# Attention with image keys: the normalised rows turned by a transposing DMA instead of TensorE

**Profiler page.** The page is one execution under the profiler, slowest core; times in us unless marked ns, Lnnn a source line. Parts: engine busy times, 40 slices in busy tenths (PEclk is TensorE's granted clock), DMA queues, the critical chain, the costliest instruction groups (busy, mean ns, idle before and its releaser), DMA issues.

```text
span 890.8 us, 25667 instructions
## 1 busy us (share of the span) xinstructions
PE 773.2 (87%) x8509; PEld 656.0 (74%) x8509; DVE 756.5 (85%) x2583; ACT 585.0 (66%) x1593; POOL 474.6 (53%) x734
## 2 busy tenths in 40 slices
PE   5996747899999999999999999999999999999785
PEld 3664547787877788878888887778787877788663
DVE  5538957999999999999999999999999999999872
ACT  1122858677777777777777777777777777777640
POOL 1211035565656666656666666656565656666552
PEclk9997969999999999999999999999999999999987
DMA  8473121222222222222222222222222222222100
GB/s 326 163 187 119 31 75 31 61 76 73 71 69 71 70 70 70 70 70 74 74 76 75 76 75 75 61 59 60 72 74 72 71 69 71 70 70 56 54 31 30
DMA packets 49892, 70.10 MB, mean 79 GB/s; under 512 B 15320, under 2 KB 31720, under 8 KB 49840
## 3 DMA queue, kind: packets, MB, share of 16 engines
q1 hardware_dynamic: 49840, 69.45, 26.2%
HBM read 36.41 MB, written 10.49 MB: 53 GB/s over the span
## 4 chain that ended last, share of the span: by engine, by line
PE 57%; DVE 17%; ACT 6%; issue 5%; SPq 1%; DMA 0%; POOL 0%; DVEq 0%; ACTq 0%; POOLq 0%
PE ps L1185 14%; PE ps L1221 11%; PE ps L1240 11%; DVE area L760 6%; PE ps L1197 6%; DVE area L925 6%; ACT area L709 5%; PE ps L1256 4%; DVE area L1002 3%; PE ps L1209 2%; PE ps L1247 2%; PE ps L1223 2%; PE ps L1173 2%; PE ps L1263 1%; SPq L378 1%
## 5 line engine op out<-in xcount | busy, mean ns | idle before, releaser
L603 ACT ACTIVATE area<-ps 128x512 f16<-128x512 f32 (+7 forms) x624 | 273.6, 462 | 149.3 <-PE ps L1256 45.0
L709 ACT ACTIVATE area<-ps,area,row_c 128x150 f32<-128x150 f32 x640 | 256.3, 484 | 49.5 <-DVE area L760 47.6
L1240 PE MATMUL ps<-t_main,area 128*128 128x187 f16 x1920 | 202.5, 246 | 3.5 <-ACT area L603 2.8
L1221 PE MATMUL ps<-wo_hl,area 128*128 128x320 f16 x960 | 163.8, 305 | 44.8 <-DVE area L1002 44.8
L501 POOL TENSOR_TENSOR area<-area,p_up 128x128 f32<-128x128 f32 x160 | 63.9, 400 | 248.4 <-ACT area L709 237.4
L1240 PEld LDWEIGHTS ps<-t_main,area 128*128 128x128 f16 x1920 | 156.5, 98 | 17.4 <-issue 11.4
L941 DVE CUSTOM_DVE_ANT_0 area<-ps,area 128x150 f32<-128x150 f32 x640 | 160.7, 305 | 9.3 <-PE ps L1247 9.2
L925 DVE TENSOR_REDUCE area<-ps 128x4 f32<-128x600 f32 x160 | 125.1, 782 | 45.9 <-PE ps L1197 38.8
L764 DVE SCALAR_TENSOR_TENSOR area<-ps,area 128x512 f16<-128x512 f32 (+2 forms) x256 | 158.4, 649 | 2.1 <-ACT area L603 1.5
L1221 PEld LDWEIGHTS ps<-wo_hl,area 128*128 128x128 f16 x960 | 91.6, 99 | 82.6 <-DVE area L1002 50.3
L1185 PE MATMUL ps<-area,wq_hl 128*128 128x128 f16 x2400 | 146.1, 220 | 3.2 <-DVE area L764 3.2
(11 more groups left out here) (110 smaller groups left out, 962.6 us busy)
## 6 DMA issues: line engine op xcount, KB each, us to landing
area<-area SPq DMA_DIRECT2D x512, 40.0 KB, 1.9
x_in<-in_x SPq DMA_DIRECT2D x32, 320.0 KB, 3.0
area<-in_x SPq DMA_DIRECT2D x32, 320.0 KB, 3.3
out<-area SPq DMA_DIRECT2D x32, 320.0 KB, 2.3
area<-in_L_xattn_W_k SPq DMA_DIRECT2D x2, 1280.0 KB, 10.3
area<-in_L_xattn_W_v SPq DMA_DIRECT2D x1, 2560.0 KB, 17.8
area<-in_L_xattn_W_k_ip SPq DMA_DIRECT2D x1, 2560.0 KB, 10.6
area<-in_L_xattn_W_v_ip SPq DMA_DIRECT2D x1, 2560.0 KB, 9.9
```

Source lines behind the costliest of these rows:

```text
L603: return nc.scalar.activation(o, i, ACT.Copy, scale=scale)
L709: last = nc.scalar.activation(e[:, g, j, :], src, ACT.Exp, bias=s_bias[:, par, j:j + 1], scale=row_c[:, u:u + 1])
L1221: nc.tensor.matmul(dst, oT[:, o_part, c, :], wo_hl[:, w_part, c, cols], start=((o_part, w_part) == PASSES[0] and c == 0), stop=False)
L1240: nc.tensor.matmul(ps[:, BANK_N + pr, hh * W:(hh + 1) * W], eT[:, par, e_part, j * P:(j + 1) * P], t_main[:, t_part, b, g * HG + j, :], st ...
```

**Starting point.**

- Time, median of 3 runs: 891.56 us (889.6 to 891.98)
- Span of the profiled execution: 890.8 us
- Mean granted TensorE clock: 0.975
- Busy share: TensorE, VectorE, ScalarE, GpSimd: 87%, 85%, 66%, 53%
- Chain that ended last: TensorE, VectorE, ScalarE: 57%, 17%, 6%

**Computes.**

```python
q = heads(hidden_states @ W_q)
k_t = heads(text_ehs @ W_k)
v_t = heads(text_ehs @ W_v)
probs_t = softmax(einsum('bhsd,bhtd->bhst', q, k_t) * attn_scale)
text_out = einsum('bhst,bhtd->bhsd', probs_t, v_t)
k_ip = heads(ip_ehs @ W_k_ip)
v_ip = heads(ip_ehs @ W_v_ip)
qsem = l2norm(einsum('bhst,bte->bhse', probs_t, text_ehs))
sem = einsum('bhse,bne->bhsn', qsem, l2norm(ip_ehs))
probs_ip = softmax(einsum('bhsd,bhnd->bhsn', q, k_ip) * attn_scale + 0.5 * sem)
ip_out = einsum('bhsn,bhnd->bhsd', probs_ip * mask, v_ip)
out = (text_out + ip_out) @ W_out + b_out + hidden_states
```

**Patch.** The normalised rows are now split while they still lie in SBUF with rows on partitions: ScalarE writes the high part (g = 2) and GpSimd the low part (g = 3), both into the new tile xs. One transposing DMA per tile, issued by SyncE behind the store of tile n - 2, writes both parts, turned, to xT. The five TensorE transposes and the two splits out of PSUM are gone. Squares of the rows move from g = 1 to g = 0 and the normalisation from g = 2 to g = 1. The query products stay in g = 4 and wait for the DMA. The factor 2^10 of the rows moves into the squares' scale.

```diff
+        xs = sb("xs", [P, 2, C], F16)
...
+            def rows_split(n):
+                sp.wait_ge(xs_hi, n + 1)
+                sp.wait_ge(xs_lo, n + 1)
+                if not before(n, 1):
+                    sp.wait_ge(q_psum[1], n)
+
+            def turn_rows():
+                sp.dma_start_transpose(xT.rearrange("p a c s -> p (a c) s"),
+                                       xs[:].rearrange("p a c -> p (a c)")).then_inc(ld_xT, 16)
...
-            stack_queries(0, 0)
-            stack_queries(1, 1)
+            for n in range(2):
+                rows_split(n)
+                turn_rows()
+                stack_queries(n, n)
...
+                if loads_ahead(n):
+                    rows_split(n + 2)
                 if not before(n, 2):
                     residual_added(sp, n - 1)
                     sp.dma_start(out_t[n - 2], y[:, u, :]).then_inc(st_y[u], 16)
+                if loads_ahead(n):
+                    turn_rows()
...
+            def rows_low(n):
+
+                pool.wait_ge(xs_hi, n + 1)
+                pool.wait_ge(xhat_ready, n + 1)
+                if not before(n, 1):
+                    pool.wait_ge(ld_xT, 16 * n)
+                nc.gpsimd.tensor_tensor(xs[:, LO], x_hat, xs[:, HI], ALU.subtract).then_inc(xs_lo, 1)
...
-                    if g == 2 and loads_ahead(n):
+                    if g == 1 and loads_ahead(n):
                         unit_rows(n + 2, u)
+                    if g == 3 and loads_ahead(n):
+                        rows_low(n + 2)
...
-                nc.scalar.activation(x_junk, x_in[:, u, :], ACT.Square, accum_out=x_sq[:, u:u + 1]
+                nc.scalar.activation(x_junk, x_in[:, u, :], ACT.Square, scale=1.0 / X_UP,
+                                     accum_out=x_sq[:, u:u + 1]
...
             def x_high(n):
-                act.wait_ge(xT_psum, n + 1)
+                act.wait_ge(xhat_ready, n + 1)
                 if not before(n, 1):
-                    act.wait_ge(q_psum[1], n)
-                copy(xT[:, HI], ps_m[:, 0:C].rearrange("p (c s) -> p c s", c=CC), X_UP
-                     ).then_inc(xT_hi, 1)
+                    act.wait_ge(ld_xT, 16 * n)
+                copy(xs[:, HI], x_hat).then_inc(xs_hi, 1)
...
-                    if g == 4 and loads_ahead(n):
+                    if g == 2 and loads_ahead(n):
                         x_high(n + 2)
...
-                    if g == 1 and loads_ahead(n):
+                    if g == 0 and loads_ahead(n):
                         row_squares(n + 2, u)
...
-            def x_low(n):
-                dve.wait_ge(xT_hi, n + 1)
-                low_part(xT[:, LO], ps_m[:, 0:C].rearrange("p (c s) -> p c s", c=CC), X_UP, xT[:, HI]
-                         ).then_inc(xT_lo, 1)
...
-                    if g == 4 and loads_ahead(n):
-                        x_low(n + 2)
...
-            def transpose_x(n):
-                pe.wait_ge(xhat_ready, n + 1)
-                for c in range(CC):
-                    last = nc.tensor.transpose(ps_m[:, c * P:(c + 1) * P], x_hat[:, c * P:(c + 1) * P], ident[:])
-                last.then_inc(xT_psum, 1)
-
             def queries(n, chunks):
 
                 if 0 in chunks:
-                    pe.wait_ge(xT_lo, n + 1)
+                    pe.wait_ge(ld_xT, 16 * n + 16)
...
-                    if g == 3 and loads_ahead(n):
+                    if g == 4 and loads_ahead(n):
                         if not before(n, 2):
                             residual_added(pe, n - 1)
                         else:
                             pe.wait_ge(q_lo[0], n + 2)
                             pe.wait_ge(q_lo[1], n + 2)
-                        transpose_x(n + 2)
-                    if g == 4 and loads_ahead(n):
                         queries(n + 2, range(4))
```

More of the change, by code:

```diff
@@ L227, in xattn_program @@
             sem(n) for n in ("xsq_ready", "xsq_guard", "xrn_ready", "xhat_ready", "rown_ready", "rowc_ready"))
-        xT_psum, xT_hi, xT_lo = (sem(n) for n in ("xT_psum", "xT_hi", "xT_lo"))
+        xs_hi, xs_lo, ld_xT = (sem(n) for n in ("xs_hi", "xs_lo", "ld_xT"))
         q_psum, q_hi, q_lo = ([sem(n + "_0123"), sem(n + "_4")] for n in ("q_psum", "q_hi", "q_lo"))
@@ L442, in unit_rows @@
                 if not before(n, 1):
-                    pool.wait_ge(xT_psum, n)
+                    pool.wait_ge(xs_lo, n)
                 nc.gpsimd.tensor_tensor(x_hat, x_in[:, u, :], repeated(x_rn[:, u:u + 1], 1, C), ALU.mult
                                         ).then_inc(xhat_ready, 1)
+            def rows_low(n):
[4 more added lines that the diff above has]
+                nc.gpsimd.tensor_tensor(xs[:, LO], x_hat, xs[:, HI], ALU.subtract).then_inc(xs_lo, 1)
             def across(k, m):
@@ L465, in _ @@
             across(4, N_WO)
+            rows_low(0)
             unit_rows(1, 1)
             across(5, N_WKI)
+            rows_low(1)
             across(6, N_WVI)
@@ L835, in factors @@
                     link(ts(F(SCR0), N(N_WQ), N(N_CTX)))
-                    link(ts(F(SCR0), F(SCR0), 2.0 ** -14))
+                    link(ts(F(SCR0), F(SCR0), 2.0 ** -4))
                     link(ts(F(C1), F(SCR0), N(N_WK)))
@@ L888, in _ @@
                     what, n = BESIDE[k]
-                    if what == "x":
-                        x_low(n)
-                    else:
+                    if what == "q":
                         q_low(n, 0)
@@ L1274, in _ @@
                             pe.wait_ge(q_lo[1], n)
-                        transpose_x(n)
-                    else:
                         pe.wait_ge(wsplit_lo, 1)
```

**Forecast.** The prediction took TensorE to bound the steady tiles; query products 1.5 us later over 30 tiles add 45 us, with the preparation hardly changed, giving 935 us, 8 times in 10 between 885 and 1010 (0.78 for slower).

**After the run.** The kernel now needs 4.0% more time.

The changed kernel takes 927.1 us (median, 926.89 to 927.97) against 891.77 us for the kernel before in the same comparison: ratio 1.0397, 95% interval 1.037 to 1.0424. It is slower by 35 us. Span of the profiled execution: 925.3 us, mean granted clock 0.967.

A forecast was written before the change was run, and what follows sets the result against it.

The forecast's parts named there:

- The saving of 0.55 us a tile by the five turns: TensorE, steady tiles: removing the five turns of the normalised rows ahead of the query products saves 0.55 us a tile.
- the rival of 875 us: Turn lands within 2.3 us of issue, TensorE never waits, 0.55 us of 30 tiles saved: 875 us; chance of faster 0.17.
- a later start of the query products moves the whole tile: TensorE, steady tiles: every later step hangs on the query products, so whatever moves their start moves the tile.
- the rows would land 1.5 us later than the queries started before: Transposing DMA ahead of the query products: rows land near 510.5 us, against queries starting at 508.99, 1.5 us later.
- The landing was put at 4.2 us after issue: Transposing DMA behind the store in one queue: lands between 2.3 and 4.6 us after issue, likeliest 4.2.
- The issue was put 0.3 us behind the low part: SyncE's queue: low part ready near 506.0 us, the store's issue takes 0.35 us, so the turn goes out near 506.3.
- The hold-up of VectorE: Fourth group's four-number VectorE operation beside GpSimd's new pass: a second cost; such an operation took 1.50 us against 0.23 alone.
- The 0.23 us that the prediction calls alone: VectorE's operation on four numbers: time taken to be without GpSimd's wide pass beside it, against 1.50 us with it.
- the loop to lose 1.5 us a tile over 30 tiles, 45 us: Loop tiles that turn rows: each loses 1.5 us as the rows land later, 45 us over 30 tiles.
- The preparation hardly changes: Preparation: the change adds hardly any time there; the predicted loss lies in the loop's 30 tiles.

**Why the prediction was right in direction and size, and where its sum was not.**

The main cause of the slowdown, shown: two separate stops of TensorE in every tile (sizes from one tile). It waits 1.38 us ahead of the query products for rows that the transposing DMA lands late, because SyncE issues that DMA behind a store that waits for VectorE's residual sum. And it stops 1.00 us ahead of the fifth group's scores, because GpSimd's new pass holds up VectorE, and through it ScalarE. With the turn issued ahead of the store the kernel took 898.8 us, with GpSimd's pass one group earlier 906.8 us, with both 874.4 us, against 927.1 us for the change and 891.8 before. The change also holds a part that helps: the moved squares and normalisation alone took the kernel before to 879.6 us. Against that, turning the rows by DMA in the way of the change costs 47.5 us; with both edits it gains 5.2 us over those moves.

- The saving of 0.55 us a tile by the five turns did not come. The turns had filled a wait for the exponentials of the fourth group, which ended at 506.34 us, 0.25 us ahead of the scores behind the turns. Even with both edits the stretch between the fourth and the fifth group's scores is only 0.14 us shorter than with the turns (3.36 against 3.50 us). So the rival of 875 us, TensorE without any wait for the DMA, gave the turns too much; that the kernel with both edits took 874.4 us is chance, as most of that gain came from the moves.
- That a later start of the query products moves the whole tile held. With the DMA issued ahead of the store the stretch ahead of them is 1.21 us shorter than in the changed kernel (2.33 against 3.54 us), and the tile 1.09 us (23.30 against 24.39).
- That the rows would land 1.5 us later than the queries started before was near: from the end of GpSimd's work on the fourth group to the queries it was 508.99 - 504.48 = 4.51 us before and 508.12 - 501.43 = 6.69 after, 2.2 us more. Two errors inside it offset in part, and that is luck. The landing was put at 4.2 us after issue and took 3.6. The issue was put 0.3 us behind the low part and came 1.55 us behind it (502.79 to 504.34): the prediction counted the time that the store's issue takes (0.35 us) but not what the store waits for. That is the term that was missed, and undoing it was worth 28 us. The kernel before showed it already: there the store at 505.97 us followed VectorE's residual sum, which ended at 505.89.
- The hold-up of VectorE was foreseen at the right operation (0.23 us before, 0.99 beside the new pass) but left out of the sum. It made the exponentials late and stopped TensorE for 1.0 us a tile; taking it away was worth 20 us. The held operation ends with the pass that holds it, at 502.81 and 502.79 us. The Trainium skill, "SBUF — State Buffer", Who interferes with whom, has VectorE, in a mode that uses two ports, and GpSimd share a pair of ports on which the later one fully blocks, and names tensor_scalar among the operations that can take it. The trace agrees with this beside the wide pass. The 0.23 us that the prediction calls alone were not quite so: GpSimd worked on ten numbers a partition then (504.43 us, 1.96 us long), and the operation was not held up by that.
- The gains were underrated. The prediction took the loop to lose 1.5 us a tile over 30 tiles, 45 us; it lost 0.98 us over 29, 28.4 us. The move of the normalisation gave 0.50 us a tile back, since it ended another hold-up of the same kind in the third group (shown by the kernel before with the moves alone). Another 0.39 us came between the first two groups, where VectorE starts its maxima 0.48 us behind the scores instead of 0.88. With both edits, where TensorE no longer waits for the DMA, 0.28 of the 0.39 us are left. I put these to the splits out of PSUM that VectorE no longer makes, and the rest to the time that VectorE gained while TensorE stood; no run took the splits away alone, so this is argued and not shown.
- "The preparation hardly changes" was wrong: 7.8 us were lost before the loop's first query products. TensorE waited 7.49 us for the first tile's turn and 3.16 us for the second's, and the second tile's products took 6.46 us at a granted clock of 0.66 instead of 4.35 us at 1.00. The first low part started 4.66 us after its high part was there, for a reason that the trace does not show. The kernel before with the moves alone has only 0.8 of the 7.8 us, which leaves 7.0 to the turning by DMA; how they divide between the waits and the clock was not tried.
- The total came out near (935 forecast, 927.1 measured) in part by luck: the loop was rated 17 us too dear and the preparation 8 us too cheap.

**What to carry to other kernels.**

A DMA that replaces engine work must be costed from the moment at which its queue can issue it: ask what the instruction ahead of it in that queue waits for, not only how long it takes. Work taken off an engine saves only what it did not hide: ask what the next operation would wait for in its place. When a wide pass moves to GpSimd, look at which small VectorE operation on the critical chain it will lie beside, and put the pass next to VectorE work that reads PSUM: with the pass one group earlier, VectorE's operation on 128 x 512 values from PSUM took 0.69 us beside it, as without it. One such hold-up is left in every kernel here, 1.50 us in the earlier trace rows beside the adding of the bias in the second group; no run took it away. The same edit can carry a helpful move and a harmful one; splitting them on the chip showed 12 us of gain inside a change that lost 35 us in all.

**What the runs showed of the hardware.**

The transposing DMA of 128 x 1280 16-bit values took 3.6 us from issue to landing and held SyncE's queue for 1.39 us, where the plain store of the same 320 KB, to HBM, took 2.5 and 0.34 us; issued ahead of the store it took 3.4 to 3.5 us, so the store ahead of it costs little. It moves in small pieces: the changed kernel's page counts 57304 packets under 512 B, against 15320 before. The Trainium skill, "Advanced Engine Details and Errata", X-Bar Transpose (TRN2), says that transposing DMAs are as fast as regular ones; from issue to landing the measurement differs here, 3.6 against 2.5 us.
